# A ring of seven PSUM banks shared with the first dense layer, one copied tile per group, ids spread by DMA

## What was changed

The dedicated bank `turn_ps` goes; seven banks form one ring in which the tiles of the groups and the blocks of the first layer follow each other in program order. Each block is one matmul on one z block (ROUNDS), copied by ScalarE into its own part of `scratch`; GpSimd adds the parts, 20 additions instead of 4, behind its indirect DMAs. The z blocks are filled from the other side: the first holds the dense inputs and two groups, the last is full, so that one z block instead of two is left for the end. ScalarE copies only tile 3 of a group; VectorE multiplies tiles 0, 1 and 2 from PSUM, 1 and 2 in one instruction where their banks are neighbours. The ids of chunks 1 to 3 are spread to 128 partitions by broadcast DMAs of 1 MB each and cast by ScalarE; only chunk 0's go through matmuls. GpSimd adds the row bases itself. The second layer's second half is split in two for its Relu.

```diff
...
-SPREAD_SLOTS = 2
...
 LAG = 2
-Y_BANKS = 6
-WARM = 7
-ROUNDS = [[0, 1, 2], [3, 4]]
-END = list(range(ROUNDS[-1][-1] + 1, 7))
+Y_BANKS = 7
...
+WARM = 7, 4
+ROUNDS = [[0], [1], [2], [3], [4], [5]]
...
+    cross 5 1, cross 5 2, ahead 1 1 1, inner 2 0, inner 2 1, ahead 1 2 1, turn 6, cross 5 3, cross 6 0
+    ahead 1 3 1, cross 6 1, cross 6 2, ahead 2 0 2, cross 6 3, cross 6 4, ahead 2 1 2, turn 7, cross 6 5, view 3 0
+    cross 7 0, ahead 2 2 2, view 3 1, cross 7 1, view 3 2, cross 7 2, ahead 2 3 2, view 3 3, cross 7 3, view 3 4
+    cross 7 4, ahead 3 0 3, view 3 5, cross 7 5, inner 3 0, ahead 3 1 3, turn 8, inner 3 1, cross 8 0, ahead 3 2 3
+    cross 8 1, cross 8 2, ahead 3 3 3, cross 8 3, cross 8 4, ahead 4 0 4, cross 8 5, cross 8 6, ahead 4 1 4
+    turn 9, cross 8 7, view 4 0, cross 9 0, ahead 4 2 4, view 4 1, cross 9 1, view 4 2, cross 9 2, ahead 4 3 4
+    view 4 3, cross 9 3, view 4 4, cross 9 4, ahead 5 0 5, view 4 5, cross 9 5, inner 4 0, ahead 5 1 5, inner 4 1
+    ahead 5 2 5, cross 9 6, ahead 5 3 5, cross 9 7
...
+N_GROUPS = sum(step in GROUPS for step in steps(PLAN))
+ZC = -(-(N_GROUPS + 1) // QZ)
+DENSE_AT = QZ * ZC - N_GROUPS - 1
...
+def z_place(m):
+    return divmod(DENSE_AT + 1 + m, QZ)
...
+COPIED = CH - 1
...
+def lying():
+    groups = 0
+    for what, *at in ORDER:
+        if (what, *at) in GROUPS:
+            for t in (0, COPIED, *range(1, COPIED)):
+                yield groups, t
+            groups += 1
+        elif what == "ahead" and at[2] == ROUNDS[at[0]][0]:
+            yield "ahead", at[0], at[1]
+LYING = list(lying())
+def bank(*what):
+    return LYING.index(what) % Y_BANKS
+def before_in_bank(*what):
+    n = LYING.index(what) - Y_BANKS
+    return LYING[n] if n >= 0 else None
...
+def products(m):
+    runs = [[0]]
+    for t in range(1, COPIED):
+        run = runs[-1] + [t]
+        places = [view_place(TILES[m][u][1]) for u in run]
+        beside = all(bank(m, u) + 1 == bank(m, u + 1) for u in run[:-1])
+        even = len({b - a for a, b in zip(places, places[1:])}) == 1 and places[-1] >= places[0]
+        if runs[-1] != [0] and beside and even:
+            runs[-1] = run
+        else:
+            runs.append([t])
+    return runs + [[COPIED]]
+PRODUCTS = [products(m) for m in range(N_GROUPS)]
...
+        spread_ps = [y_ps[:, 4:6, :], y_ps[:, 2:4, :]]
...
         last = N_GROUPS - 1
-        free = [n for n in range(Y_BANKS) if n not in [bank(last, t) for t in range(CH)]]
-        h1_ps = [turn_ps[:, :], y_ps[:, free[0], :], y_ps[:, free[1], :], y_ps[:, bank(last, 1), :]]
-        h2_ps = [y_ps[:, bank(last, 0), :], y_ps[:, bank(last, 2), :]]
+        used = [bank(last, t) for t in range(CH)]
+        h1_ps = [y_ps[:, n, :] for n in range(Y_BANKS) if n not in used] + [y_ps[:, used[0], :]]
...
+            def load_ids(i):
+                sp.dma_start(ids_wide[:, i - 1, :, :], ids_rows[i:i + 1, :, :].broadcast_to([P, CH, BATCH])).then_inc(
+                    ids_wide_landed[i - 1], 16)
...
+            pool.wait_ge(ids_cols_landed, 16)
+            nc.gpsimd.tensor_tensor(rows_sb[:, :], ids_cols_sb[:, 0, :], ids_cols_sb[:, 1, :], ALU.add).then_inc(rows_ready, 1)
             pool.wait_ge(rows_ready, 1)
...
-            def copy_ids(n):
+            def spread_ids(n):
                 act.wait_ge(ids_spread, n + 1)
-                s = n % SPREAD_SLOTS
-                nc.scalar.copy(looked_ids[:, 2 * n:2 * n + 2, :], y_ps[:, 2 * s:2 * s + 2, :]).then_inc(ids_copied, 1)
+                nc.scalar.copy(looked_ids[:, 2 * n:2 * n + 2, :], spread_ps[n]).then_inc(ids_copied, 1)
+            def wide_ids(i):
+                act.wait_ge(ids_wide_landed[i - 1], 16)
+                nc.scalar.copy(looked_ids[:, CH * i:CH * i + CH, :], ids_wide[:, i - 1, :, :]).then_inc(ids_copied, 1)
...
-                    act.wait_ge(prod_ready, PRODS * (m - COPY_SLOTS + 1))
-                for s, t in enumerate(FROM_COPY):
-                    nc.scalar.copy(y_copy[:, m % COPY_SLOTS, s, :], y_ps[:, bank(m, t), :]).then_inc(y_copied, 1)
+                    act.wait_ge(prod_ready, products_to(m - COPY_SLOTS + 1))
+                nc.scalar.copy(y_copy[:, m % COPY_SLOTS, :], y_ps[:, bank(m, COPIED), :]).then_inc(y_copied, 1)
...
-            act.wait_ge(merged, NB1 * (len(ROUNDS) - 1))
-            act.wait_ge(prod_ready, PRODS * last)
             for n in range(NB1):
+                act.wait_ge(merged, NB1 * (len(ROUNDS) - 2) + n + 1)
                 act.wait_ge(h1_opened, n + 1)
                 nc.scalar.copy(h1_ps[n], h1_part[:, 0, n, :]).then_inc(h1_laid, 1)
-            for zc in range(N_GROUPS - LAG, N_GROUPS):
-                if last_in_chunk(zc):
-                    copy_z(z_place(zc)[0])
+            copy_z(ZC - 1)
...
-            def products(m):
+            def multiply(m):
                 dve.wait_ge(y_ready, m + 1)
-                place = [view_place(v) for x, v, leaves in TILES[m]]
-                for t in FROM_PSUM:
-                    nc.vector.tensor_tensor(prod[:, m % PROD_SLOTS, t, :], y_ps[:, bank(m, t), :], emb_t[:, place[t], :],
-                                            ALU.mult).then_inc(prod_ready, 1)
-                a, b = (place[t] for t in FROM_COPY)
-                if a == b:
-                    emb = emb_t[:, a:a + 1, :].broadcast_to([P, 2, BATCH])
-                else:
-                    emb = emb_t[:, a:b + 1:b - a, :]
-                dve.wait_ge(y_copied, len(FROM_COPY) * (m + 1))
-                nc.vector.tensor_tensor(prod[:, m % PROD_SLOTS, FROM_COPY[0]:CH:2, :], y_copy[:, m % COPY_SLOTS, :, :],
-                                        emb, ALU.mult).then_inc(prod_ready, 1)
+                for run in PRODUCTS[m][:-1]:
+                    t, n = run[0], len(run)
+                    a, b = (view_place(TILES[m][u][1]) for u in (t, run[-1]))
+                    if a == b:
+                        emb = emb_t[:, a:a + 1, :].broadcast_to([P, n, BATCH])
+                    else:
+                        emb = emb_t[:, a:b + 1:(b - a) // (n - 1), :]
+                    nc.vector.tensor_tensor(prod[:, m % PROD_SLOTS, t:t + n, :],
+                                            y_ps[:, bank(m, t):bank(m, t) + n, :], emb, ALU.mult).then_inc(prod_ready, 1)
+                dve.wait_ge(y_copied, m + 1)
+                nc.vector.tensor_tensor(prod[:, m % PROD_SLOTS, COPIED, :], y_copy[:, m % COPY_SLOTS, :],
+                                        emb_t[:, view_place(TILES[m][COPIED][1]), :], ALU.mult).then_inc(prod_ready, 1)
...
+                tiles = [(m, t) for t in range(CH)]
+                if products_before(*tiles):
+                    pe.wait_ge(prod_ready, products_before(*tiles))
+                if copies_before(*tiles):
+                    pe.wait_ge(y_copied, copies_before(*tiles))
+                if blocks_before(*tiles):
+                    pe.wait_ge(ahead_copied, blocks_before(*tiles))
                 for t, (x, v, leaves) in enumerate(TILES[m]):
                     mm = nc.tensor.matmul(y_ps[:, bank(m, t), :], m_sb[DIM * t:DIM * t + DIM, m, :],
                                           emb_t[DIM * t:DIM * t + DIM, x // CH, :], start=True, stop=True)
...
             def hidden1_ahead(r, n, zc):
                 if (r, n, zc) == (0, 0, 0):
...
-                if zc == ROUNDS[r][0] and ahead_number(r, n):
-                    pe.wait_ge(ahead_copied, ahead_number(r, n))
-                mm = nc.tensor.matmul(turn_ps[:, :], w1_sb[:, zc, P * n:P * n + P], z_sb[:, zc, :],
+                if zc == ROUNDS[r][0]:
+                    if products_before(("ahead", r, n)):
+                        pe.wait_ge(prod_ready, products_before(("ahead", r, n)))
+                    if copies_before(("ahead", r, n)):
+                        pe.wait_ge(y_copied, copies_before(("ahead", r, n)))
+                    if blocks_before(("ahead", r, n)):
+                        pe.wait_ge(ahead_copied, blocks_before(("ahead", r, n)))
+                mm = nc.tensor.matmul(y_ps[:, bank("ahead", r, n), :], w1_sb[:, zc, P * n:P * n + P], z_sb[:, zc, :],
                                       start=(zc == ROUNDS[r][0]), stop=(zc == ROUNDS[r][-1]))
...
             def open_hidden1(n):
                 if n == 0:
+                    pe.wait_ge(prod_ready, products_to(last))
+                    pe.wait_ge(y_copied, last)
                     pe.wait_ge(ahead_copied, NB1 * len(ROUNDS))
                 if n == NB1 - 1:
-                    pe.wait_ge(y_copied, len(FROM_COPY) * last + 1)
+                    pe.wait_ge(prod_ready, products_with(last, 0))
...
-            def hidden1(zc, n):
-                pe.wait_ge(z_copied, zc + 1)
-                if zc == END[0]:
-                    pe.wait_ge(h1_laid, n + 1)
-                mm = nc.tensor.matmul(h1_ps[n], w1_sb[:, zc, P * n:P * n + P], z_sb[:, zc, :],
-                                      start=False, stop=(zc == ZC - 1))
-                if zc == ZC - 1:
```

(228 more changed lines are left out.)

17 lines of the change are left out of this document (3 added, 14 removed).

## The program it belongs to

```python
e = jnp.stack([tbl_0[ids[:, 0]], tbl_1[ids[:, 1]], ...], axis=1)  # 512 x 40 x 32, f32
iidx, jidx = jnp.triu_indices(40, k=1)                            # 780 pairs
z = jnp.einsum('bpd,pde,bpe->bp', e[:, iidx, :], bilinear_matrices, e[:, jidx, :])
h = jnp.concatenate([z, dense_ctx], axis=1)                       # 512 x 796
h = jnp.maximum(h @ W_top1 + b_top1, 0.0)                         # 512
h = jnp.maximum(h @ W_top2 + b_top2, 0.0)                         # 256
y = h @ W_top3
```

## Baseline

| What | Before |
| --- | --- |
| profiled execution: time / span | 198.11 us / 196.3 us |
| TensorE, VectorE, ScalarE, GpSimd busy | 178.8, 152.4, 107.0, 116.8 us |
| indirect DMAs: shortest, mean, count | 0.94, 1.156 us, 96, about 0.30 us between them |
| last indirect DMA issued / first group's matmuls | 143.50 / 38.40 us |
| last product of the groups ends | 177.37 us |
| second layer starts / ends on TensorE | 185.74 / 192.6 us |
| TensorE idle at most between 60 and 112 us | 4.3 us once, 3.5 us once |

### One profiled run, no edit

One profiled execution on the slowest core, in us unless ns is written; L12 is line 12 of the kernel. 1 busy time (PEld: TensorE's weight loads), 2 busy tenths in 40 slices (PEclk: granted clock), 3 DMA queues, 4 the chain that ended last, 5 costly groups with the idle time before them and its releaser, 6 DMA issues.

```text
span 196.3 us, 3350 instructions
## 1 busy us (share of the span) xinstructions
PE 178.8 (91%) x1336; PEld 51.3 (26%) x1337; DVE 152.4 (78%) x201; ACT 107.0 (55%) x177; POOL 116.8 (60%) x105
## 2 busy tenths in 40 slices
PE   6599999977999998999579999999979999999993
PEld 1334444321212212221021222222212222213440
DVE  2577879699999999999596878878899787881201
ACT  5726799256944974444346562625456574374210
POOL 2878778777887887888787888887830221020000
PEclk9999999999999999999978999999999999999999
DMA  5952999101000100000010000000000000000000
GB/s 136 285 216 57 341 378 350 18 10 18 10 12 10 17 10 10 10 17 10 10 17 10 13 9 11 13 10 10 10 10 7 0 0 0 0 3 0 0 3 0
DMA packets 8089, 10.08 MB, mean 51 GB/s; under 512 B 2797, under 2 KB 6129, under 8 KB 8069
## 3 DMA queue, kind: packets, MB, share of 16 engines
q1 hardware_dynamic: 4712, 8.18, 12.3%
q0 software_dynamic: 3072, 1.58, 5.1%
q10 hardware_dynamic: 288, 0.10, 0.2%
HBM read 9.85 MB, written 0.00 MB: 50 GB/s over the span
## 4 chain that ended last, share of the span: by engine, by line
POOL 56%; PE 22%; issue 15%; DVE 3%; DMA 3%; ACTq 0%; ACT 0%
POOL gathered L374 56%; PE z_ps L622 5%; PE y_ps L612 5%; PE turn_ps L634 4%; PE y_ps L694 4%; PE y_ps L653 3%; DMA base_sb<-in_base 1%; DVE prod L512 1%; DMA gathered<-in_table,rows_sb 1%; PE turn_ps L653 1%; DVE prod L520 1%; DVE prod L543 0%; PE y_ps L646 0%; DVE emb_t L505 0%; PE z_ps L700 0%
## 5 line engine op out<-in xcount | busy, mean ns | idle before, releaser
L374 POOL DMA_INDIRECT gathered<-in_table,rows_sb x96 | 111.0, 1156 | 32.2 <-issue 28.9
L426 ACT COPY y_copy<-y_ps 128x512 f32<-128x512 f32 x100 | 53.7, 589 | 48.4 <-PE y_ps L612 48.1
L512 DVE TENSOR_TENSOR prod<-y_ps,emb_t 128x512 f32<-128x512 f32 x100 | 63.9, 679 | 14.4 <-PE y_ps L612 14.4
L612 PE MATMUL y_ps<-emb_t,m_sb 32*128 32x512 f32 x400 | 58.0, 649 | 10.3 <-DVE prod L512 8.2
L520 DVE TENSOR_TENSOR prod<-y_copy,emb_t 128x1024 f32<-128x1024 f32 x50 | 61.2, 1224 | 0.1
L622 PE MATMUL z_ps<-prod,sel_z_sb 128*32 128x512 f32 x400 | 53.9, 611 | 0.3 <-DVE prod L512 0.3
L612 PEld LDWEIGHTS y_ps<-emb_t,m_sb 32*128 32x128 f32 x400 | 16.1, 185 | 52.2 <-DVE prod L512 28.8
L499 DVE TENSOR_SCALAR onehot<-scratch,row_of_sb 128x2048 bf16<-128x2048 int16 (+1 forms) x36 | 24.8, 745 | 6.0 <-PE y_ps L573 4.3
L573 PE MATMUL y_ps<-onehot,byte 128*32 128x512 bf16 x276 | 22.9, 394 | 0.0
L634 PE MATMUL turn_ps<-z_sb,w_sb 128*128 128x512 f32 x40 | 22.5, 645 | 0.0
L418 ACT COPY emb_t<-emb_t 32x512 f32<-32x512 f32 (+1 forms) x30 | 18.5, 616 | 3.4 <-issue 2.8
(11 more groups left out here) (45 smaller groups left out, 62.1 us busy)
## 6 DMA issues: line engine op xcount, KB each, us to landing
m_sb<-in_m_in SPq DMA_DIRECT2D x6, 512.0 KB, 9.2
w_sb<-in_w SPq DMA_DIRECT2D x1, 1792.0 KB
gathered<-in_table,rows_sb POOLq DMA_INDIRECT x96, 2.4
small_sb<-in_small SPq DMA_DIRECT2D x2, 640.0 KB, 5.0
small_sb<-in_small SPq DMA_DIRECT2D x2, 512.0 KB, 4.5
w_sb<-in_w SPq DMA_DIRECT2D x1, 512.0 KB
m_sb<-in_m_in SPq DMA_DIRECT2D x1, 128.0 KB, 12.1
sel_dense_sb<-in_sel_dense SPq DMA_DIRECT2D x1, 64.0 KB, 4.1
```

The lines of the kernel that those rows point to most:

```text
L374: pool.indirect_dma_start(out=gathered[:, g, u, :], out_offset=None, in_=table[:, :], in_offset=bass.IndirectOffsetOnAxis(ap=rows_sb[:, GA ...
L426: nc.scalar.copy(y_copy[:, m % COPY_SLOTS, s, :], y_ps[:, bank(m, t), :]).then_inc(y_copied, 1)
L512: nc.vector.tensor_tensor(prod[:, m % PROD_SLOTS, t, :], y_ps[:, bank(m, t), :], emb_t[:, place[t], :], ALU.mult).then_inc(prod_ready, 1)
L612: mm = nc.tensor.matmul(y_ps[:, bank(m, t), :], m_sb[DIM * t:DIM * t + DIM, m, :], emb_t[DIM * t:DIM * t + DIM, x // CH, :], start=True, s ...
```

## Measured

Slower: a run takes 2.2% more time than it did.

The changed kernel takes 201.72 us (201.11 to 202.58, four runs) against 198.22 us for the kernel before: a ratio of 1.022, 95% interval 1.012 to 1.032. The kernel became slower by about 2%; whether by more than 2%, the interval leaves open. 188 us was predicted, with 193.5 us as the upper end.

The account below looks back on a forecast made before the run. With gathers no longer deciding, the group stream on TensorE (about 130 us) and VectorE (128 us) was the bound. Start 35 us plus 135 us gave 170; 16 us of end gave 186, 1.8 us more 188 us, 8 in 10 between 184 and 193.5.

Parts of the forecast that it names:

- the sum itself: Whole kernel: groups start at 35 us, stream takes 135 us, end 16 us, 1.8 us between span and time: 188 us.
- Gathers that end sooner: The 96 indirect DMAs on GpSimd: 5 to 10 us less, chunk 9 there by about 138 us and no longer deciding.
- The start of the groups: Before the first group: twelve of sixteen id matmuls go, 3.5 us counted, start at 35 us instead of 38.40.
- The length of the stream: First group to last product: TensorE about 130 us, VectorE 128 us, with stalls 135 us; last product ends at 170 us.
- The end: After the last product: four first-layer matmuls leave, the last z copy (0.6 us) comes in; 16 us instead of 18.9.
- The way to slower that was named: Shared ring: each of 24 blocks delays the next group's tiles, at 1 us each, about 204 us.

## Looking back

### Why the prediction was wrong

The main cause of the slower time is a queue on GpSimd. The change stores each block of the first layer as a part of its own, which needs 20 additions of parts instead of 4, and GpSimd's program has them all behind its 96 gathers (indirect DMAs). When the gathers end, 12 are due and one more comes due meanwhile; the 13 run back to back for 15.89 us, and VectorE's next product with both operands in SBUF (on-chip memory), otherwise 0.68 us, is held until all of them are through, 16.5 us. TensorE waits 14.9 us for it, and its first two steps after that run at a granted clock of 0.52. With the 20 additions left out the kernel took 185.92 us, and with all 20 kept but every product taken straight from PSUM (where matmuls put their results) 185.01 us, against 201.72 us as changed; the kernel before took 198.1 us beside those two runs. With 13 additions on unused memory put behind its gathers and nothing else changed, the kernel before went to 216.83 us.

- **The step that failed** is the sum itself: it had terms for matmuls, products, gathers and the end, and put the additions at nothing without a reason. The prediction counted on the stream of groups being bound by TensorE (130 us) or VectorE (128 us), and GpSimd was looked at only up to the last gather. It knew that a VectorE product with two SBUF operands lengthens a gather, and did not ask the reverse, what GpSimd's work does to such a product: 16.5 us instead of 0.68. The 20 additions of 1.28 us each (the mean of the four before) could be seen in the change, and that they pile up too: the new PLAN has blocks that are to be added (`ahead 1 1 1`, `ahead 1 2 1`) before `turn 6`, when four of the six fetched chunks are still to come. In the changed kernel the first such part was stored at 68.6 us and the last gather ended at 128.4 us.
- **Gathers that end sooner**: right in direction, too small in size. A gather that starts inside a product with two SBUF operands takes up to 1.91 us instead of 0.94. With the copied tiles halved the mean fell from 1.156 to 0.999 us, 15.1 us over the 96, where 5 to 10 us were estimated; the last gather was issued at 127.43 instead of 143.50 us, 1 us of that because the first one started sooner. The prediction's own reasoning gives this size: if the chance of a meeting and the time lost both halve, a quarter of the excess over 0.94 us is left, about 5 of 20.7 us, and 15.5 us are saved. The slip touched the time little: with the additions left out, chunk 9's last gather was issued at 127.5 us and its transpose came in its turn in PLAN at 136.6 us, close to the 138 us by which the forecast had it there. With every product taken from PSUM the mean fell to 0.971 us, and the last gather was issued at 124.86 us. These two lines from the kernel before show one such meeting:

```profile
60.27 1.21 DVE L520 TENSOR_TENSOR prod<-y_copy,emb_t 128x1024 f32<-128x1024 f32 x1
60.38 1.91 POOL L374 DMA_INDIRECT gathered<-in_table,rows_sb  x1 [0.30 <-issue]
```

- **The start of the groups**: right in the number. The first group's matmuls start at 34.89 us, predicted 35 us, before 38.40 us. That it was the id matmuls left out was not shown by a run of its own.
- **The length of the stream**: right but for the queue. From there to the last product it took 131.7 us with the additions left out (34.99 to 166.72 us), predicted 135 us, of which 5 us for stalls; as changed 148.3 us (34.89 to 183.21 us).
- **The end**: right. From the last product to the end of the span 16.5 us, predicted 16, before 18.9. The trace has what was forecast: four first-layer matmuls there instead of eight, and before them the last z copy, 0.57 us.
- **The way to slower that was named** (each of the 24 first-layer blocks delays the next group in the shared ring by 1 us, 204 us) comes near the measured time by luck. With the same ring and the same blocks, but no additions, the kernel took 185.92 us. Its sum does not come out either: 24 blocks at 1 us each on top of 188 us would be 212 us.
- **The pieces beside the whole**: the product is 15.8 us longer than its 0.68 us, but TensorE still had work for about 1 us of that and waits 14.9 us. With 1.9 us more for the matmuls at the lower clock (2.09 + 1.86 us for two steps that otherwise take 2.07) that makes 16.7 us. Leaving the additions out took 16.5 us off the span of the profiled execution (199.7 to 183.2 us) and 15.8 us off the median. Leaving out eight of them gave back 10.3 us, 1.29 us for each.

### What to carry to other kernels

Work that is put behind a long row of DMAs on GpSimd can cost its whole pile-up at once: count how much is due when the row ends, and ask which VectorE instructions with two SBUF operands will meet it. What was run as a cure is to let the VectorE instructions on the critical path take one operand from PSUM, which gave 185.01 us with all the additions kept. To spread such work so that no queue forms was not run; the seven additions of the changed kernel that came one by one after the queue met no such product, and the products there took 0.67 to 0.68 us. And in this profile an engine that is blocked looks busy (16.5 us of "work" for a product of 128x512 elements), so look at an instruction's mean against its size before its busy share.

### What the runs showed of the hardware

- A VectorE product with two SBUF operands that meets GpSimd additions waited until the whole queue was through: 6.77 us with 5 additions, 16.52 and 16.88 us with 13. It did not slip in between two of them, even where its record starts first: at 128.31 us, 0.06 us before the last gather ended and 0.08 us before the first addition. The Trainium skill, SBUF — State Buffer, section "Who interferes with whom", says that a VectorE instruction with two SBUF inputs contends with a GpSimd instruction that reads SBUF, and that one with at most one SBUF input, outside the two-port modes, does not. The traces agree on both: 16.5 us for the one kind, six products in 4.75 us beside 15 additions for the other.
- It works the other way round as well: a gather issued 0.1 us into a 1.21 us product took 1.91 us instead of 0.94. With those products halved, the 96 gathers took 15.1 us less in all.
- In a TensorE pause of 14.9 us the granted clock fell to 0.5 of full, the lower of its two levels (1.2 of 2.4 GHz). The first matmuls after the pause, from 145.48 to 149.44 us, still ran at it (0.52 from 144.8 to 149.5 us), and the next 4.7 us at 1.00.
